# A decoder layer: TensorE's program for attention blocks 1 to 13 as straight code or as three loops

## What was changed

The three loops over j on PE become one loop of the language in which the kernel is written, which runs as the program is built: thirteen bodies stand one behind the other, j is a constant in each, and so are the waits and addresses that hang on j alone. The flags that a block gets are those of before. The inner loop in each body stays a loop of the chip, and the programs of ACT, DVE and GpSimd are not touched.

```diff
             block_pe(0, first=True)
-            with pe.Fori(1, H - 2) as j:
-                block_pe(j)
-            with pe.Fori(H - 2, H + 1) as j:
-                block_pe(j, a_by_tile=True)
-            with pe.Fori(H + 1, NBLK - 2) as j:
-                block_pe(j, a_by_tile=True, by_tile=True)
+            for j in range(1, NBLK - 2):
+                block_pe(j, a_by_tile=j >= H - 2, by_tile=j > H)
             block_pe(NBLK - 2, nxt=False, by_tile=True)
```

## The program it belongs to

```python
xn = _layernorm(x, gamma_media, beta_media)        # x: the context, 6404 x 128
ln = _layernorm(latents, gamma_lat, beta_lat)      # 1024 x 128
q = ln @ Wq + bq
kv = jnp.concatenate([xn, ln], axis=1) @ Wkv + bkv
k, v = jnp.split(kv, 2, axis=-1)                   # then to 8 heads
sim = jnp.einsum('bhid,bhjd->bhij', q * DH ** (-0.5), k)
out = jnp.einsum('bhij,bhjd->bhid', jax.nn.softmax(sim, axis=-1), v)
out = out @ Wo + bo                                # heads joined first
```

## The kernel as it stood

| what | value |
|---|---|
| time, median of 3 runs (lowest to highest) | 1765.81 us (1763.61 to 1766.6) |
| time of the profiled execution | 1766.59 us |
| span of its trace | 1764.8 us |
| PE matmul busy | 1698.3 us (96%) |
| DVE busy | 1450.4 us (82%) |
| ACT busy | 1087.9 us (62%) |
| PE's share of the chain that ended last | 88% |
| instruction transfers, both queues, whole span | 55 packets, 0.73 MB |

### One profiled run, no edit

One profiled execution on the slowest core, in us unless ns is written; L12 is line 12 of the kernel. 1 busy time (PEld: TensorE's weight loads), 2 busy tenths in 40 slices (PEclk: granted clock), 3 DMA queues, 4 the chain that ended last, 5 costly groups with the idle time before them and its releaser, 6 DMA issues.

```text
span 1764.8 us, 31344 instructions
## 1 busy us (share of the span) xinstructions
PE 1698.3 (96%) x9273; PEld 860.6 (49%) x9273; DVE 1450.4 (82%) x2318; ACT 1087.9 (62%) x1333; POOL 272.3 (15%) x356
## 2 busy tenths in 40 slices
PE   6978999999999999999999999999999999999996
PEld 4855444444444444444444444444444444444585
DVE  7958988888888879797878888888879797877667
ACT  4555666666666666666666666666666666567663
POOL 4745993000000000000000000000000000001363
PEclk8989999999999999999999999999999999999998
DMA  5001110000000000000000000000000000000101
GB/s 179 2 1 37 55 55 4 0 0 0 0 0 0 0 0 0 0 0 0 0 0 0 0 1 0 0 0 0 0 0 0 0 0 0 1 0 1 54 25 43
DMA packets 20669, 20.24 MB, mean 11 GB/s; under 512 B 6735, under 2 KB 18259, under 8 KB 20230
## 3 DMA queue, kind: packets, MB, share of 16 engines
q1 hardware_dynamic: 19494, 17.20, 3.2%
q0 software_dynamic: 1120, 2.31, 0.4%
HBM read 15.27 MB, written 4.23 MB: 11 GB/s over the span
## 4 chain that ended last, share of the span: by engine, by line
PE 88%; DVE 5%; issue 3%; ACT 2%; POOL 0%; DMA 0%; DVEq 0%; ACTq 0%; POOLq 0%
PE PS L1875 88%; ACT p_arena L1040 1%; DVE mxs L1438 1%; DVE mxs L1719 1%; ACT p_arena L1033 1%; DVE w_arena L1219 0%; DVE z_arena L1767 0%; DVE w_arena L1393 0%; DMA w_arena<-in_x 0%; ACT z_arena L876 0%; POOL p_arena L814 0%; DVE w_arena L1207 0%; DVE m_arena L1520 0%; DVE p_arena L1470 0%; DVE m_arena L1399 0%
## 5 line engine op out<-in xcount | busy, mean ns | idle before, releaser
L1030 ACT ACTIVATE p_arena<-PS 128x1024 f16<-128x1024 f32 (+1 forms) x480 | 484.4, 1009 | 523.5 <-PE PS L1875 523.3
L1875 PE MATMUL PS<-a_arena,z_arena 128*128 (+1 forms) x2832 | 746.6, 380 | 1.5 <-DVE a_arena L1734 1.4
L1875 PE MATMUL PS<-p_arena,z_arena 128*128 128x512 f16 x2800 | 740.6, 379 | 1.4 <-ACT p_arena L1040 0.3
L1470 DVE TENSOR_TENSOR p_arena<-p_arena 128x1024 f16<-128x1024 f32 (+1 forms) x480 | 574.2, 1196 | 100.5 <-ACT p_arena L1033 90.2
L1438 DVE TENSOR_REDUCE mxs<-PS 128x512 f32 (+1 forms) x900 | 581.8, 667 | 86.6 <-PE PS L1875 83.2
L1033 ACT ACTIVATE p_arena<-PS 128x1024 f32<-128x1024 f32 (+1 forms) x480 | 482.0, 1004 | 0.0
L1875 PEld LDWEIGHTS PS<-a_arena,z_arena 128*128 (+1 forms) x2832 | 274.1, 98 | 326.8 <-issue 2.0
L1875 PEld LDWEIGHTS PS<-p_arena,z_arena 128*128 128x128 f16 (+1 forms) x2800 | 269.3, 98 | 311.8 <-ACT p_arena L1040 8.8
L1875 PE MATMUL PS<-z_arena,a_arena 128*128 (+3 forms) x1024 | 353.4, 360 | 10.4 <-DVE mxs L1438 8.1
L785 POOL IOTA r_arena<- 128x16 f32 x1 | 0.1, 145 | 1296.4 <-DVE acc L1484 1296.4
L1875 PEld LDWEIGHTS PS<-z_arena,a_arena 128*128 (+1 forms) x1024 | 97.8, 98 | 143.7 <-DVE mxs L1438 26.2
(11 more groups left out here) (323 smaller groups left out, 1019.4 us busy)
## 6 DMA issues: line engine op xcount, KB each, us to landing
w_arena<-in_L_ffn_gate_up_w SPq DMA_DIRECT2D x8, 512.0 KB, 3.6
p_arena<-in_ctx SPq DMA_DIRECT2D x2, 1600.0 KB, 9.1
w_arena<-in_L_ffn_down_w SPq DMA_DIRECT2D x8, 256.0 KB, 3.9
a_arena<-in_L_xattn_Wkv SPq DMA_DIRECT2D x1, 1024.0 KB, 5.7
a_arena<-xg_dram SPq DMA_DIRECT2D x12, 65.0 KB, 2.0
xg_dram<-VO SPq DMA_DIRECT2D x1, 715.0 KB, 7.4
xg_dram<-VO SPq DMA_DIRECT2D x1, 650.0 KB, 8.9
w_arena<-in_x SPq DMA_DIRECT2D x1, 512.0 KB, 4.3
```

Source lines behind the costliest of these rows:

```text
L1030: s.activation(Phi[:, r % 3, 0:w], ps, ACT.Exp, scale=1 / SSC).then_inc(hi_ready, 1)
L1470: v.tensor_tensor(Plo[:, r % 3, at:w], P32[:, r % 2, at:w], Phi[:, r % 3, at:w], ALU.subtract).then_inc(lo_ready, 1)
L1875: return t.matmul(o, l, r, start=start, stop=stop)
```

## Timing with the edit

The edit saved 0.53% of the run time.

The written-out kernel takes 1756.42 us (median of 5, 1753.74 to 1758.39) against 1765.31 us before (median of 5): 0.9947 of the time, 95% interval 0.9936 to 0.9959. That is 8.9 us less, outside the range that was forecast.

The account below looks back on a forecast made before the run. PE's matmuls were taken to bound the kernel where the change acts. A gain of 0 to 0.1 us a block and a code-fetch cost of 0 to 0.1 us summed to nought: 1765.5 us, range 1762.3 to 1770 us.

Parts of the forecast that it names:

- the sequencer runs ahead of the array: At the outer loop's jump PE keeps its pace, so the jump costs nothing; gain of 0 to 0.1 us a block.
- PE's idle time: Removed sequencer work pays only where PE stood still: 0.52 and 0.60 us in looped blocks, 0.78 us in block 14.
- Block 14: Already written out but for its inner loop; it has the same 0.44 us pause and keeps PE's pace while fetching its body.
- the pause of 0.44 us at the inner loop: The only pause that shows, once a block at the inner loop's entry; it ends on DVE's maximum, whose program stays.
- the jumps and the waits on registers: Twelve-odd outer-loop jumps and register arithmetic for waits, all removed by the change; gain 0 to 0.1 us a block.
- The fetch of more code: A few dozen more instruction packets for the written-out bodies, on queues all but empty; cost 0 to 0.1 us a block.

## Review

### Why the prediction was wrong

**The main cause.** Writing the blocks out made constants of the addresses of 24 short products (128 columns) near the end of each of the attention blocks 6 to 13. In the loops, 18 register instructions stood at and among them, and the wait for VectorE's accumulation stood on the first. So the address arithmetic began only when that wait was over (0.04 us after it in all eight blocks), with only the last of the six long products ahead still to run, and PE took the short ones at 93 to 101 ns each, not 56. That was 1.04 to 1.22 us a block, 9.11 us in eight blocks, and the time fell by 8.9 us. With the three loops kept and constant addresses in these products alone, the kernel took 1755.49 us (0.9938 of before, 0.9921 to 0.9955) and had the same block lengths to 0.01 us.

**The step that failed** was "the sequencer runs ahead of the array", read at one place, the jump between two blocks, and taken to hold in the whole block; so the prediction put the gain at 0 to 0.1 us a block. At the jump products of 512 columns run, 216 ns each, and that leaves time for register work. It did not hold at the 24 short products, where the wait held the register instructions back. With loops and registers kept, but the wait ahead of six long products and the short ones behind those, the same arithmetic cost next to nothing: 93.66 us a block (93.70 in one) and 1755.16 us in all. In block 6, 2.6 us went by from the start of the first of the 18 to that of the last in both forms, against 1.34 us for the short products alone. What differed is the lead: with the move the first started 1.2 us before the first short weight load, and without it 0.37 us. The written-out kernel with the same move had 93.65 to 93.66 us, so the move itself gave nothing. The Trainium skill ("Advanced Engine Details and Errata", Sequencer Loop) says that an engine instruction is pushed into a queue, where it waits, while a control instruction is executed by the sequencer's own code; the trace agrees in so far as, in block 9, PE's weight loads paused for 0.57 us behind a wait on a register instruction and for 0.23 us where the wait was on the product itself.

**A second step failed with it:** PE's idle time, 0.5 to 0.6 us a block, was taken for all that could be won, as PE was busy 94.20 of 94.80 us. Busy time did not tell slow products from fast ones. The sign was in the rows used: a block with its products cut by tile was 1.2 us longer than one without (94.80 against 93.60 us), though 24 products of 128 columns have as many columns as the 6 of 512 that they stand in for. After the change both take 93.60 us.

**Block 14 was the wrong stand-in** for a written-out block. The prediction took it as proof that writing out gains nothing, since it is written out in the kernel before already. It showed that writing out does not shorten the pause of 0.44 us at the inner loop, which held (that pause is still 0.44 us). But block 14 makes no queries for a later block, so the 24 products are not in it.

**What held:** the jumps and the waits on registers cost nothing. Blocks 1 to 5 take 93.61 or 93.62 us in either form, and blocks 6 to 13 came to 93.66 us with the loops kept and only the 24 products' addresses constant. The fetch of more code cost nothing that shows: over the thirteen blocks 32 packets and 0.52 MB came on the instruction queue where 8 and 0.13 MB had come, and no block grew longer.

```profile
q8 instruction: 32, 0.52, 0.2%
q14 instruction: 2, 0.02, 0.0%
```

That a register address is itself slow was tried and is not so: the 24 products made a second time, with the same registers and no arithmetic among them, added 1.26 us and not 2.42.

**Open:** a price for one such register instruction that holds elsewhere. The trace gives each a run time of 46 to 143 ns in block 6, but what a block loses hangs on where they stand: with 3 of the 18 left, 0.11 to 0.25 us a block stayed; with 16 left, 0.67 to 0.91 us. Blocks 9 to 13 lost 0.1 us more than 7 and 8; there VectorE's accumulation ended 0.28 us after the last weight load of the long products had started, and not 0.15, and the register instructions, which wait for it, came 0.13 us later. The wait alone was not moved without the products.

### What to carry to other kernels

In this kernel unrolling an engine's loop paid where short instructions have address arithmetic among them and a wait ahead that keeps the sequencer from working it out early; where each product takes 216 ns it paid nothing. Before unrolling, look at what stands between such a wait and the first short instruction: putting the wait and a few long instructions ahead of the arithmetic gave the same 93.66 us a block without a longer program. And compare stretches that do the same number of columns: a difference in their length with the busy share unchanged was a slow issue here, which PE's idle time did not show. The profile's rows for the engine's queue (PEldq) give the register instructions and their times, though no busy time counts them.

### What was not expected of the hardware

The position of a wait decided whether 18 register instructions cost about 1.1 us or next to nothing: with the wait on the first of them the 24 products took 2.24 to 2.42 us, with six products of 512 columns between it and them 1.34 us (1.38 in one block). Products whose operands are addressed by registers ran at the pace of constant ones: 24 more of them, with no arithmetic among them, added 1.26 us. Thirteen written-out bodies, each with an inner loop, brought 0.39 MB more code in and left blocks 1 to 5, whose query products have 512 columns, at 93.61 to 93.62 us.
